# Image 5's value expansion, the one-hot digits, the node places and 72 of the 128 scatters change place; five row buffers instead of four

## The edit

- The ten copies of the first stage's last image (image 5) are issued on GpSimd's queue behind attention's two clears and ahead of the key gathers, no longer in the convolution's part ahead of the clears.
- The eight one-hot operations run one per strip in strips 0 to 7 and read the counting row from SBUF, no longer from PSUM and all in a row ahead of attention. The count is taken at strip 9 instead of 2.
- The six steps of the node places move from the table part to strips 36, 38, 40, 42, 44 and 56 of attention.
- In the first stage's table, the squares go from GpSimd to ScalarE and the scales from GpSimd to VectorE; GpSimd issues 72 of the 128 scatters there, eight per cut of the table as its rows are done. The second stage issues the other 56.
- The ring of row and edge buffers has five entries instead of four.

```diff
-AHEAD = 4
+AHEAD = 5
 EARLY = 6
 EARLY_STRIPS = 74
+EARLY_SCATTERS = 72
...
-                for n in range(N):
+                for n in range(N - 1):
...
-                if late is not None and 2 <= i < 2 + WIN:
+                if index is None and 2 <= i < 2 + WIN:
                     late(sp, i - 2)
+                if index is not None and i == index.SHIFT_AT:
+                    index.store_shift(sp)
+                if index is not None and i == index.PLACE_AT[-1] + 8:
+                    index.store_places(sp)
...
                 pool.memset(q_exp[1][:], 0.0).then_inc(zeroed, 1)
+                for kx in range(WIN):
+                    late(pool, kx)
                 index.gather_keys(pool)
...
+                if index is not None and i < 2 * index.COLS // HOT:
+                    index.hots(dve, i)
                 if index is not None and i == index.COUNT_AT:
                     index.totalled(dve)
                     index.grouped_at(dve)
+                if index is not None and i in index.PLACE_AT:
+                    index.place_step(dve, index.PLACE_AT.index(i))
...
-    COUNT_AT = 2
+    COUNT_AT = 9
...
-        dve.tensor_copy(self.psI, self.iota[:]).then_inc(self.iota_set, 1)
         done(dve.tensor_scalar(self.dst[:], self.key[:], SRC_BITS, NODES - 1, ALU.logical_shift_right, ALU.bitwise_and))
         done(dve.tensor_scalar(self.group[:], lasts, 127, None, ALU.bitwise_and))
         done(dve.tensor_copy(self.digit[:, 0, :], self.group[:]))
         done(dve.tensor_scalar(self.group[:], lasts, 7, None, ALU.logical_shift_right))
         done(dve.tensor_copy(self.digit[:, 1, :], self.group[:]))
-        dve.wait_ge(self.iota_set, 1)
-        for g in range(self.COLS // HOT):
-            for d in range(2):
-                m = dve.tensor_tensor(self.hot[d][:, g * HOT:(g + 1) * HOT, :], self.psI.unsqueeze(1).to_broadcast([128, HOT, 128]),
-                                      self.digit[:, d, g * HOT:(g + 1) * HOT].unsqueeze(2).to_broadcast([128, HOT, 128]), ALU.is_equal)
-        m.then_inc(self.hot_ready, 1)
+
+    def hots(self, dve, i):
+        g, d = divmod(i, 2)
+        dve.tensor_tensor(self.hot[d][:, g * HOT:(g + 1) * HOT, :], self.iota[:].unsqueeze(1).to_broadcast([128, HOT, 128]),
+                          self.digit[:, d, g * HOT:(g + 1) * HOT].unsqueeze(2).to_broadcast([128, HOT, 128]), ALU.is_equal)\
+           .then_inc(self.hot_ready, 1)
 
     def count(self, pe):
-        pe.wait_ge(self.hot_ready, 1)
+        pe.wait_ge(self.hot_ready, 2 * self.COLS // HOT)
...
-        sp.wait_ge(self.stored, 48)
-
-    STEP_AT = (0, 1, 2, 3, 4, 5, 6, 7, 8, 9, 10, 13)
+
+    STEP_AT = (0, 1, 2, 3, 4, 5)
+    PLACE_AT = (36, 38, 40, 42, 44, 56)
+    SHIFT_AT = 50
...
+    def place_step(self, dve, i):
+        done, keep = self.link, self.keep
+        keyf = self.keys[:].bitcast(F32)
+        upto, pos, none = self.upto, self.pos, self.none
+        if i == 0:
+            dve.wait_ge(self.keys_in, 16 * 128)
             done(dve.tensor_scalar(self.keys[:], self.keys[:], SRC_BITS, NODES - 1, ALU.logical_shift_right, ALU.bitwise_and))
-        elif i == 7:
+        elif i == 1:
             done(dve.tensor_copy(keyf, self.keys[:]))
...
+    def scatter(self, pool, b_dram, placed, lo, hi):
+        keep = self.keep
+        for t in range(lo, hi):
+            pool.indirect_dma_start(out=b_dram, out_offset=bass.IndirectOffsetOnAxis(ap=keep.posi[:, 1, t:t + 1], axis=0),
+                                    in_=keep.node_dst[:, t, :], in_offset=None,
+                                    bounds_check=EDGES - 1, oob_is_err=False).then_inc(placed, 16)
...
-                if index is not None and k == 9:
-                    index.store_shift(sp)
                 if index is not None and k == COUNT - 2:
-                    index.store_places(sp)
+                    sp.wait_ge(index.stored, 48)
...
-                if 2 <= i and not first:
+                if 2 <= i:
                     scale(dve, i - 2)
                 if index is not None and i in index.STEP_AT:
                     index.step(dve, index.STEP_AT.index(i))
 
-        if first:
+        if index is not None:
             @block.gpsimd
             def _(pool):
-                for i in range(COUNT + 2):
-                    if i < COUNT:
-                        squares(pool, i)
-                    if 2 <= i:
-                        scale(pool, i - 2)
+                pool.wait_ge(index.placed, 1)
+                for k, (a, b) in enumerate(cuts):
+                    if a < EARLY_SCATTERS:
+                        pool.wait_ge(row_done, k + 1)
+                        index.scatter(pool, b_dram, b_placed, a, min(b, EARLY_SCATTERS))
...
-                if i < COUNT and not first:
+                if i < COUNT:
                     squares_act(act, i)
...
-        for t in range(128):
+        for t in range(EARLY_SCATTERS, 128):
```

More of the change, by code:

```diff
@@ L913, in _, with attention_part @@
                 sort_at[at]()
-def attention_part(nc, block, lasting, io, lo, hi, t1_dram, q_dram, kpad_dram, vwin_dram, t2_dram, widened, index=None, begin=None, over=None, late=None):
+def attention_part(nc, block, lasting, io, lo, hi, t1_dram, q_dram, kpad_dram, vwin_dram, t2_dram, widened, late, index=None, begin=None, over=None):
     with ExitStack() as ctx:
@@ L924, in attention_part @@
         COUNT = hi - lo
-        image0 = EARLY if late is not None else 0
+        image0 = EARLY if index is None else 0
         HALF = BLOCKS // 2
@@ L1253, in __init__ @@
         self.key_in = sem("i_key_in"); self.done_sem = sem("i_done"); self.hot_ready = sem("i_hot_ready"); self.counted = sem("i_counted")
-        self.totals = sem("i_totals"); self.based = sem("i_based"); self.grouped = sem("i_grouped"); self.iota_set = sem("i_iota_set")
+        self.totals = sem("i_totals"); self.based = sem("i_based"); self.grouped = sem("i_grouped");
         self.firsts = sem("i_firsts"); self.limits = sem("i_limits"); self.stored = sem("i_stored"); self.edge_stored = sem("i_edge_stored")
@@ L1260, in place @@
     def place(self, bank):
-        self.psI, self.psC, self.psB = bank[:, 128:256], bank[:, 256:384], bank[:, 384:385]
+        self.psC, self.psB = bank[:, 128:256], bank[:, 384:385]
     def load(self, sp):
@@ L1357, in step @@
         same = out[:, :, 3, :]
-        keyf = self.keys[:].bitcast(F32)
-        upto, pos, none = self.upto, self.pos, self.none
         if i == 0:
@@ L1376, in step @@
             dve.tensor_scalar(out[:, :, 1, :], out[:, :, 1, :], FAR, None, ALU.mult).then_inc(self.limits, 1)
-        elif i == 6:
+    def place_step(self, dve, i):
[4 more added lines that the diff above has]
+            dve.wait_ge(self.keys_in, 16 * 128)
             done(dve.tensor_scalar(self.keys[:], self.keys[:], SRC_BITS, NODES - 1, ALU.logical_shift_right, ALU.bitwise_and))
-        elif i == 7:
+        elif i == 1:
             done(dve.tensor_copy(keyf, self.keys[:]))
-        elif i == 8:
+        elif i == 2:
             done(dve.tensor_tensor(keyf, keyf, self.node_id[:].unsqueeze(2).to_broadcast([128, 128, GROUP]), ALU.is_le))
-        elif i == 9:
+        elif i == 3:
             done(dve.tensor_reduce(self.inside[:], keyf, AX.X, ALU.add))
-        elif i == 10:
+        elif i == 4:
             dve.scalar_tensor_tensor(upto[:], self.inc[:], float(GROUP), self.inside[:], ALU.mult, ALU.add).then_inc(self.summed_up, 1)
@@ L1389, in step @@
             dve.tensor_copy(pos[:, 1, 1:128], upto[:, 0:127])
-        elif i == 11:
+        elif i == 5:
             dve.wait_ge(self.shift_in, 16)
@@ L1409, in __init__, with table_part @@
         self.row = None
-def table_part(nc, block, lasting, weights_of, keep, io, lo, hi, first, t2_dram, z_dram, table_dram, adst_dram, index=None, edge_in=None, over=None):
+def table_part(nc, block, lasting, weights_of, keep, io, lo, hi, first, t2_dram, z_dram, table_dram, adst_dram, index=None, edge_in=None, b_dram=None, b_placed=None, over=None):
     with ExitStack() as ctx:
@@ L1450, in table_part @@
         turns = lambda k: sum(len(parts(i)) for i in range(k + 1))
[L1452 to L1456, removed]
         def squares_act(act, k):
@@ L1649, in __init__ @@
         self.rows_in = [lasting_sem(f"e_rows_in{i}") for i in range(AHEAD)]
-        self.b_placed = lasting_sem("e_b_placed"); self.b_gathered = lasting_sem("e_b_gathered")
+        self.b_placed = None; self.b_gathered = lasting_sem("e_b_gathered")
         self.b_started = sem("e_b_started")
@@ L2225, in build_program, with widen @@
     y = dram("y", [EXPERTS * C, TOKENS])
+    def widen(n, widened):
+        rows = vpad[n]
+        return lambda eng, kx: eng.dma_start(
+            vwin[n, :, kx], bass.AP(rows.tensor, rows.offset + kx * C, [[PW * C, PH], [QCOLS * C, BLOCKS], [1, C]])).then_inc(widened[n], 16)
     with ExitStack() as lasting:
@@ L2231, in build_program @@
             widened = [soft(f"v_widened{n}") for n in range(EARLY)]
```

(8 more changed lines are left out.)

## The program it belongs to

```python
x = conv(x)                     # 32 paths: 1x1, 3x3, 1x1, batch norms and relus, summed, + x
t = x.reshape(B, H * W, C)      # 8 images of 56x56 tokens, C = 64
t = t + attention(ln(t))        # 8 heads, each query sees its 7x7 window
# ffn: a graph attention over 262144 edges + 16384 loops picks 2 of 4 experts per token
h = (x_flat @ W_gat).reshape(M, 4, 4)
a_src, a_dst = (h * att_src).sum(-1), (h * att_dst).sum(-1)
e = leaky_relu(a_src[src] + a_dst[dst], 0.2)
ee = exp(e - segment_max(e, dst)[dst])
agg = segment_sum(h[src] * ee / segment_sum(ee, dst)[dst], dst) + b_gat
w, i = top2(layernorm(agg).mean(heads)); softmax(w)
t = t + sum(gate[ei] * (gelu(x @ W1[ei] + b1[ei]) @ W2[ei] + b2[ei]) for ei in range(4))
```

## Baseline

| | |
|---|---|
| median of 3 runs | 5132.74 us (5124.02 to 5147.74) |
| profiled execution, its own time | 5115.46 us |
| its span | 5113.6 us |
| busy PE / DVE / ACT / POOL | 2557.7 / 2428.5 / 1511.7 / 2685.4 us |
| VectorE's first clear of attention starts | 1128.35 us |
| attention's first scores start, first stage | 1222.65 us |
| key gathers on GpSimd, start of first and last | 1276.41 and 1465.07 us |
| last scale of the table, first stage, starts | 1907.92 us |
| GpSimd's first instruction of the second stage | 1934.89 us |
| first and last start of the row gathers | 2108.2 and 4811.5 us |
| first use of a row buffer by VectorE | 2698.3 us |

### One profiled run, no edit

How to read it: one execution, slowest core, us unless ns; L and a number is a source line. 1 busy time by engine, 2 the same in 40 slices (tenths; PEclk the granted TensorE clock), 3 DMA queues, 4 the chain that set the end, 5 groups by cost and what they waited for, 6 DMA issues and landing times. The chain is left out here.

```text
span 5113.6 us, 46024 instructions
## 1 busy us (share of the span) xinstructions
PE 2557.7 (50%) x13822; PEld 1737.0 (34%) x13822; DVE 2428.5 (47%) x3757; ACT 1511.7 (30%) x5754; POOL 2685.4 (53%) x2539
## 2 busy tenths in 40 slices
PE   5877788753999965884992422022201221022032
PEld 2444444433888852444882200000000000000022
DVE  6988778772899853543785111011110111011187
ACT  1333333322888821443781211011101111011000
POOL 1011121121730036777777777777777777777464
PEclk8777778755999956866895666566656665566565
DMA  4687887763444343653443211011111111111144
GB/s 91 107 128 126 111 115 114 105 84 60 106 111 103 91 118 55 103 92 76 109 95 92 61 45 45 8 45 45 45 13 40 45 45 38 13 43 43 39 162 151
DMA packets 561627, 398.74 MB, mean 78 GB/s; under 512 B 371620, under 2 KB 485452, under 8 KB 558180
## 3 DMA queue, kind: packets, MB, share of 16 engines
q1 hardware_dynamic: 357656, 241.70, 19.1%
q10 hardware_dynamic: 97931, 114.22, 12.1%
q0 software_dynamic: 105792, 39.88, 8.4%
HBM read 249.97 MB, written 160.83 MB: 80 GB/s over the span
## 5 line engine op out<-in xcount | busy, mean ns | idle before, releaser
L1678 POOL DMA_INDIRECT e_row<-scratch_table,k_edge x2048 | 2026.4, 989 | 678.1 <-issue 678.1
L1832 PE MATMUL f_psY<-f_hid,f_w 128*128 128x512 f32 x392 | 209.7, 685 | 1451.7 <-ACT f_hid L1793 1451.7
L1721 DVE TENSOR_TENSOR e_e<-e_row,e_b 128x512 f32<-128x512 f32 x16 | 11.2, 701 | 1748.5 <-DMA e_row<-scratch_table,k_edge 1748.4
L405 POOL DMA_DIRECT2D scratch_vwin<-scratch_vpad x60 | 168.0, 2804 | 1010.0 <-DMA scratch_vpad<-v_c 577.4
L1832 PEld LDWEIGHTS f_psY<-f_hid,f_w 128*128 128x128 f32 x392 | 81.5, 219 | 1577.2 <-issue 1568.8
L1135 ACT ACTIVATE prob_a<-psS_a,low_a 128x100 f32<-128x100 f32 x1568 | 512.5, 371 | 62.2 <-DVE low_a L1174 58.1
L543 PE MATMUL psH_c<-h_c,c_w 128*128 128x448 f32 x1008 | 524.6, 613 | 8.6 <-ACT h_c L666 4.9
L1060 PE MATMUL psS_a<-keys_a,q_exp_a 84*128 84x100 f32 x3136 | 417.2, 287 | 173.9 <-DMA keys_a<-in_kfeat 162.2
L1747 ACT ACTIVATE e_weight<-e_drop 128x1024 f32<-128x1024 f32 x16 | 16.9, 1056 | 1644.2 <-DVE e_drop L1730 1644.2
L565 PE MATMUL psE_c<-stack_c,c_w 75*128 75x448 bf16 x896 | 356.5, 444 | 237.5 <-DVE acc_c L897 211.0
L897 DVE SCALAR_TENSOR_TENSOR acc_c<-psE_c,acc_c 128x896 f32<-128x896 f32 x392 | 426.2, 1087 | 81.2 <-PE psE_c L565 77.6
(11 more groups left out here) (291 smaller groups left out, 4811.7 us busy)
## 6 DMA issues: line engine op xcount, KB each, us to landing
stack_c<-scratch_parts_c ACTq DMA_DIRECT2D x504, 112.0 KB
val_a<-scratch_vwin SPq DMA_DIRECT2D x112, 350.0 KB
e_row<-scratch_table,k_edge POOLq DMA_INDIRECT x2048
scratch_y<-f_y ACTq DMA_DIRECT2D x49, 512.0 KB, 2.8
scratch_state<-e_state SPq DMA_DIRECT2D x16, 1536.0 KB, 6.3
g_y<-scratch_y SPq DMA_DIRECT2D x24, 1024.0 KB, 7.6
scratch_parts_c<-h2p_c ACTq DMA_DIRECT2D x56, 336.0 KB, 7.7
keys_a<-scratch_kpad SPq DMA_DIRECT2D x112, 155.0 KB
```

Of the source, the lines that this page charges most:

```text
L405: eng.dma_start(vwin_dram[image0 + n, :, kx], bass.AP(rows.tensor, rows.offset + kx * C, [[PW * C, PH], [QCOLS * C, BLOCKS], [1, C]])).the ...
L1678: pool.indirect_dma_start(out=self.row[s][:, f, :], out_offset=None, in_=table_dram[0:NODES], in_offset=bass.IndirectOffsetOnAxis(ap=keep. ...
L1832: m = pe.matmul(psY[par][:, e // 2, :], w2[:, e, :], hid[e][:], start=e % 2 == 0, stop=e % 2 == 1)
```

## Forecast, written ahead of the run

GpSimd's scatters and gathers set the end from the second stage's start, so that start and the scatters left count: 5132.7 - 73.5 (earlier attention) + 20 (lost in attention) - 97 (scatters) = 4982 us, range 4950 to 5020.

## Timing with the edit

Faster: a run takes 1.7% less time than it did.

| | before | after |
|---|---|---|
| median | 5132.92 us of 4 runs (5124.02 to 5147.74) | 5049.32 us of 4 runs (5048.57 to 5051.15) |
| ratio | | 0.9834, 95% interval 0.9812 to 0.9856 |
| profiled execution, its own time / span | 5115.46 / 5113.6 us | 5051.15 / 5049.3 us |

The kernel became 1.7% faster: 83.6 us by the medians, where 151 us were forecast; the measured time lies above the range of 4950 to 5020 us.

A forecast was written before the change was run, and what follows sets the result against it.

The forecast's parts named there:

- The scatters' price: Second stage, GpSimd's queue: 72 scatters fewer at 1.34 us each save 97 us.
- The earlier start of attention: Start of attention: with both query-buffer clears ahead of image 5's copies, attention starts about 73.5 us earlier.
- The keys were there in time: Attention: keys should arrive close to strip 36; a short stall was called possible.
- of some 35 us about 20 should be lost: Attention: one-hots (17.68 us) and place steps (about 17 us) on nearly full VectorE and TensorE cost about 20 us.
- the first strips, at half clock, hide a part of the one-hots: Attention's first strips: running at half clock, they hide a part of VectorE's added work; no separate size given.
- Table. ... I count zero.: First stage's table: place steps leave, VectorE gains scales, 97 us of scatters run beside some 110 us; net zero.
- The fifth buffer: Second stage: four buffers would fill before VectorE first reads one; the fifth, 169 us of gathers, covers that.
- VectorE's first use of a row: Second stage: VectorE first reads a buffer about 50 us earlier than the 2698.3 us of before.
- The strongest way to a slower kernel: Attention: clock stays at half, strips take 12.2 us, not about 7.3; time about 5345 us; slower by over 0.5%: 0.02.

## Looking back

### Why the kernel got faster, and by half of what was forecast

**The main cause of the outcome: 72 scatters left GpSimd's queue in the second stage, worth 99 us, and the rest of the change gave some of it back.** In the second stage GpSimd issues scatters and gathers one after another and sets the end. The stretch ahead of its first row gather fell from 173.3 to 73.9 us. With the change made but all 128 scatters left in the second stage the kernel took 5152.35 us, 103 us more than with 72 of them moved and 0.35% longer than before (ratio 1.0035, 1.0016 to 1.0054).

**The scatters' price was right**: 72 x 1.34 = 97 us were forecast, 99.4 us measured.

**The earlier start of attention was nearly right**: 73.5 us were forecast from the two clears' distance. First scores came 68.1 us earlier after the first clear; about 5 us went to loads that now run beside image 5's ten copies (the first twelve query loads took SyncE 15.0 us to issue, 7.1 before), though no run here parted the two. The keys were there in time: their last gather was issued at 1485.2 us, and the first place step ran at 1500.25 us without a wait.

**The step that failed first: "of some 35 us about 20 should be lost" in attention.** It was 56 us: 20.4 for the one-hots, 35.1 for the place steps. The forecast treated VectorE's new work as an amount to be held against the 10% that VectorE was idle over the whole part. What counted was that much of it fell into single strips. A place operation of 2.29 us made TensorE pause 1.99 us, and its granted clock fell from 1.00 to half; with four such operations of 2.3 to 4.4 us, nine strips took 9.1 to 12.9 us instead of 7.3. TensorE: Matmul & The Clock Gate, a page of the Trainium skill, says under "Part 1" that the array runs at 1.2 or 2.4 GHz by how busy it has lately been; the trace agrees, with 0.50 in the stretch from 1686 to 1692 us and 1.00 around it. With the four large place operations cut into 32 pieces of 0.4 to 0.7 us, one or two per strip, attention took 22.7 us less and the clock stayed at 1.00 through them; whether the shorter operation or the smaller share per strip did it was not parted. With the eight one-hots back ahead of attention it took 21.0 us less. With both, and the squares moved as below, attention took 594.4 us, 12.8 us more than before: by that kernel's trace 8 us in the 24 strips with pieces and 5 us at the last two place steps, while the first 15 strips cost 0.3 us more than before.

The forecast said that the first strips, at half clock, hide a part of the one-hots. It was the other way round: from 1200 to 1310 us, in the strips of the one-hots and of the count, the clock went back and forth between half and full (0.75 in the mean), and 18.3 us of one-hots cost 20.4 us.

**The second step that failed: "Table. ... I count zero."** The table grew from 130.6 to 160.9 us. The forecast weighed work on VectorE and GpSimd and overlooked where on ScalarE the squares stand. In the changed kernel they are issued behind copies that wait for TensorE, so that VectorE, ScalarE and TensorE took turns and a cut took 8.9 us. The Trainium skill, on the page TensorE: Matmul & The Clock Gate, under "Architectural detail", calls ScalarE's and VectorE's queues strict FIFO; the trace agrees, with squares at 1840.32 us of rows that were ready at 1836.4 us. With the squares first in ScalarE's turn a cut took 5.4 us and the table 136.6 us, with the same work. Of the 6 us above before the scatters are the likely cause, which now end last (22.7 us between the table's last store and the second stage, 11.5 before), but no run tried it. The rival, that the 72 scatters lengthened the table, fell: with none of them there it took 161.0 us.

**The fifth buffer was judged rightly in kind**: with four, GpSimd stood still once for 21.2 us and the kernel took 5063.50 us. It matters only because the gathers now start 65 us earlier while VectorE's first use of a row, forecast about 50 us earlier, came 44 us later (2742.3 us, 2698.3 before). That use follows the second stage's start, which was to come 53.5 us earlier (73.5 less 20) and by the stretches came 18 us later (-68.1, +56.0, +30.3), with the later end of the convolution in this profile 35 us.

**The strongest way to a slower kernel** was named as a clock that stays at half in attention. It did so in part, by turns of about 10 us behind pauses of TensorE and not for want of a pause ahead of attention: from 1345 to 1490 us the clock was 1.00.

The errors sum up: attention 36 us and the table 30 us beyond forecast, the start 5 us, less 2 us of the scatters, are 69 us, and the forecast missed by 67. With squares first, place pieces and one-hots ahead together the median was 4991.60 us (5004 us by the ratio), in the forecast's range; that is another kernel than the one forecast.

### What to carry to other kernels

Before filling an engine's idle share with work from elsewhere, ask how much of it falls to one turn against the slack of that turn, not only how much there is: four operations of 2.3 to 4.4 us, 13.4 us in all, cost 29.5 us in turns of 7.3 us, and cut into pieces of 0.7 us or less and spread over 24 turns 8 us. When an operation moves to another engine, draw the round trip again with every engine's order of issue; a position behind a wait can cost more than the operation (here 24 us for 16 squares of 0.63 us). And price the queue that sets the end by its count of instructions: the 72 indirect transfers of 1.3 us that left it were worth 99 us, more than the 84 us that the whole change gained.

### What the runs showed of the hardware

- A pause of TensorE of 1.8 to 2.0 us, amid otherwise dense work, came as a rule with a fall of the granted clock to half, during the pause or within 2 us behind it. The falls at 1511 and 1685 us in the changed kernel both came that way. It is no law: in one profile a pause of 1.77 us at the same place left the clock at full. There the strips around it took 1.5 us more than before the change, and with the fall 4.0 to 5.6 us more.
- An indirect transfer of 128 rows cost GpSimd 1.3 us of issue here (about 1.0 us and a gap of 0.30), a scatter of 16-byte rows and a gather of 80-byte rows alike. Beside a convolution and attention 512 gathers took 1.37 us each (703 us), against 1.32 us in the mean.
- The convolution, whose own operations are the same in all, ended anywhere from 1128 to 1153 us in eight profiles. This kernel's comparisons below 10 us need the stretches of a trace.
